# First unit of adjT issued ahead of GpSimd's small operations, with the wait for x dropped, the score weights' product moved and VectorE's early work reordered

## What was changed

GpSimd issues unit 0 before its four memsets and the identity matrix, and no longer waits for the first part of x before the other units. The five small loads on ScalarE's queue are put in another order and given two semaphores instead of one. VectorE takes the statistics of x's last part earlier, normalises two tiles instead of one of chunks 2 and 3, and ScalarE computes the deviations of both these chunks before their features. The product that makes the score weights goes from after `first(1)` to after `second_dense(0)`, from bank 7 to bank 3, and its copy from ahead of all tests to behind test 7. The low parts of the second layer now come after 3, 8, 12 and 16 tests; before, after 4, 9, 14 and 16.

```diff
-    by_dve = (2, 1, 1, 1)
+    by_dve = (2, 1, 2, 2)
...
+            load(0)
             pool.memset(b.eps_sb, EPS).then_inc(s_const, 1)
...
-            load(0)
-            pool.wait_ge(s_x[0], 16)
             for u in range(1, T):
                 load(u)
...
             first_norm(1)
             first_statistics(2)
+            first_statistics(3)
             first_low(1)
             first_norm(2)
-            first_statistics(3)
+            first_norm(3)
             first_low(2)
-            first_norm(3)
             first_low(3)
-            dve.wait_ge(s_wa, 1)
-            dve.tensor_copy(score_w, bank(7)[:, 0:2]).then_inc(s_wac, 1)
-            for u in range(4):
+            for u in range(3):
                 test(u)
             second_low(0)
-            for u in range(4, 9):
+            for u in range(3, 8):
                 test(u)
+            dve.wait_ge(s_wa, 1)
+            dve.tensor_copy(score_w, bank(3)[:, 0:2]).then_inc(s_wac, 1)
             second_low(1)
-            for u in range(9, 14):
+            for u in range(8, 12):
                 test(u)
             second_low(2)
-            for u in range(14, 16):
+            for u in range(12, 16):
                 test(u)
             second_low(3)
...
-            for dst, src in ((b.w0_sb, W0), (b.b0_sb, b0), (b.b0c_sb, b0c), (b.war_sb, W1T), (b.a_sb, a1)):
+            for dst, src in ((b.w0_sb, W0), (b.b0c_sb, b0c)):
                 act.dma_start(dst, src).then_inc(s_ld, 16)
+            for dst, src in ((b.a_sb, a1), (b.war_sb, W1T), (b.b0_sb, b0)):
+                act.dma_start(dst, src).then_inc(s_wld, 16)
...
-            for c in range(C):
+            for c in range(2):
                 first_std(c)
                 first_features(c)
+            first_std(2)
+            first_std(3)
+            first_features(2)
+            first_features(3)
...
             def second_dense(c):
                 pe.wait_ge(s_act1, c + 1)
-                if c == 0:
-                    pe.wait_ge(s_wac, 1)
-                else:
+                if c > 0:
                     pe.wait_ge(s_lo1, c)
...
             first(0)
-            first(1)
-            pe.wait_ge(s_ld, 5 * 16)
-            pe.matmul(bank(7)[:, 0:2], b.war_sb, b.a_sb, start=True, stop=True).then_inc(s_wa, 1)
-            for u in (2, 3, 4):
+            for u in (1, 2, 3, 4):
                 first(u)
             first_dense(0)
             first(5)
             second_dense(0)
+            pe.wait_ge(s_wld, 3 * 16)
+            pe.matmul(bank(3)[:, 0:2], b.war_sb, b.a_sb, start=True, stop=True).then_inc(s_wa, 1)
             first(6)
```

More of the change, by code:

```diff
@@ L236, in build_fast @@
     s_ld = sem("s_first_constants_loaded")
+    s_wld = sem("s_score_weights_loaded")
     s_later = sem("s_second_constants_loaded")
@@ L845, in rows_back @@
                 act.activation(chunk(ub_sb, c), bank(row_bank[c]), ACT.Copy, scale=1.0 - SLOPE).then_inc(s_ubc, 1)
-            for dst, src in ((b.w0_sb, W0), (b.b0_sb, b0), (b.b0c_sb, b0c), (b.war_sb, W1T), (b.a_sb, a1)):
+            for dst, src in ((b.w0_sb, W0), (b.b0c_sb, b0c)):
                 act.dma_start(dst, src).then_inc(s_ld, 16)
+            for dst, src in ((b.a_sb, a1), (b.war_sb, W1T), (b.b0_sb, b0)):
+                act.dma_start(dst, src).then_inc(s_wld, 16)
             act.preload_act_table_set("sqrt_and_others")
             act.wait_ge(s_const, 5)
-            for c in range(C):
+            for c in range(2):
                 first_std(c)
                 first_features(c)
+            first_std(2)
+            first_std(3)
+            first_features(2)
+            first_features(3)
             act.preload_act_table_set("silu_and_others")
-            act.wait_ge(s_ld, 5 * 16)
+            act.wait_ge(s_ld, 2 * 16)
             for c in range(C):
@@ L966, in first_dense @@
             def first_dense(c):
-                pe.wait_ge(s_ld, 5 * 16)
+                pe.wait_ge(s_ld, 2 * 16)
                 pe.wait_ge(s_t1, c + 1)
@@ L987, in second @@
                 pe.wait_ge(s_unit[c * Q + a], 16)
+                if (a, c) == (0, 3):
+                    pe.wait_ge(s_wac, 1)
                 for t in tiles(a):
```

## What the kernel has to compute

```python
h = relu(layernorm(x))
x1 = swish((adj @ h) @ W + b)
x  = x + swish((adj @ x1) @ W + b)
h  = relu(layernorm(x))
XW = h @ W1                                # 128 features
Z1 = leaky_relu((XW @ a_row)[:, None] + (XW @ a_col)[None, :], 0.01)
den = exp(Z1); num = adj @ den
att = where(num != 0, den / num, 0)
x  = x + adj @ (att @ XW)
```

## Where the time went without the edit

| | before |
|---|---|
| time, median of 3 runs | 164.65 us (164.61 to 165.57) |
| the profiled execution: its own time / its span | 164.7 us / 162.8 us |
| TensorE busy | 143.9 us (88%) |
| VectorE busy | 92.6 us (57%) |
| ScalarE busy | 61.1 us (38%) |
| GpSimd busy | 32.9 us (20%) |
| adjT's 16 issues, median from issue to landing | 22.2 us |
| mean granted TensorE clock | 0.998 |

### One profiled run, no edit

How to read it: one execution, slowest core, us unless ns; L and a number is a source line. 1 busy time by engine, 2 the same in 40 slices (tenths; PEclk the granted TensorE clock), 3 DMA queues, 4 the chain that set the end, 5 groups by cost and what they waited for, 6 DMA issues and landing times.

```text
span 162.8 us, 2301 instructions
## 1 busy us (share of the span) xinstructions
PE 143.9 (88%) x833; PEld 112.3 (69%) x833; DVE 92.6 (57%) x246; ACT 61.1 (38%) x117; POOL 32.9 (20%) x60
## 2 busy tenths in 40 slices
PE   0039999999998999999999799799989999999990
PEld 0027868777786788888976436565878889888870
DVE  0786799999999931490536576980577141100331
ACT  2467522021220211533746732797588262000000
POOL 4795000000000303303003166795000000000000
PEclk9999999999999999999999999999999999999999
DMA  4999999999984200000222040303000000000033
GB/s 114 328 422 421 419 415 408 419 419 413 423 323 146 115 4 0 0 2 0 63 70 64 2 129 18 97 0 80 24 0 0 4 0 0 0 0 0 2 133 137
DMA packets 7489, 22.84 MB, mean 140 GB/s; under 512 B 1051, under 2 KB 3772, under 8 KB 5298
## 3 DMA queue, kind: packets, MB, share of 16 engines
q0 software_dynamic: 3040, 17.94, 29.3%
q1 hardware_dynamic: 3856, 4.58, 9.2%
q10 hardware_dynamic: 578, 0.13, 0.5%
HBM read 20.69 MB, written 2.10 MB: 140 GB/s over the span
## 4 chain that ended last, share of the span: by engine, by line
PE 56%; DVE 28%; ACT 6%; issue 3%; DMA 2%; POOL 1%; DVEq 0%; ACTq 0%; POOLq 0%
DVE odd L506 20%; PE psB L1235 9%; PE psB L1236 9%; PE psA L992 8%; PE psA L993 8%; PE psB L1220 3%; PE psA L1220 3%; PE psB L1075 3%; DMA x_sb<-x 2%; PE psB L1182 2%; ACT h_sb L785 2%; DVE lo L481 2%; PE psA L1196 1%; ACT hi L790 1%; PE psA L1197 1%
## 5 line engine op out<-in xcount | busy, mean ns | idle before, releaser
L961 PE MATMUL psB<-at_r,hi 128*128 128x512 f32 x64 | 27.9, 436 | 11.2 <-DMA at_r<-adjT 11.1
L506 DVE SCALAR_TENSOR_TENSOR odd<-at_r 128x2048 bf16<-128x2048 f32 x16 | 36.6, 2289 | 1.3
L992 PE MATMUL psA<-at_r,hi 128*128 128x512 f32 x64 | 26.2, 409 | 0.6 <-DVE lo L496 0.6
L962 PE MATMUL psB<-at_r,lo 128*128 128x512 f32 x64 | 26.1, 408 | 0.0
L1235 PE MATMUL psB<-at_r,y_hi 128*128 128x512 f32 x64 | 25.2, 394 | 0.0
L993 PE MATMUL psA<-at_r,lo 128*128 128x512 f32 x64 | 25.0, 391 | 0.0
L1236 PE MATMUL psB<-at_r,y_lo 128*128 128x512 f32 x64 | 24.9, 390 | 0.0
L961 PEld LDWEIGHTS psB<-at_r,hi 128*128 128x128 f32 x64 | 12.8, 201 | 15.8 <-DMA at_r<-adjT 13.0
L962 PEld LDWEIGHTS psB<-at_r,lo 128*128 128x128 f32 x64 | 12.8, 199 | 2.8 <-issue 0.2
L992 PEld LDWEIGHTS psA<-at_r,hi 128*128 128x128 f32 x64 | 12.0, 188 | 3.5 <-DVE lo L496 1.0
L993 PEld LDWEIGHTS psA<-at_r,lo 128*128 128x128 f32 x64 | 12.1, 188 | 2.4 <-issue 0.2
(11 more groups left out here) (205 smaller groups left out, 218.9 us busy)
## 6 DMA issues: line engine op xcount, KB each, us to landing
at_r<-adjT POOLq DMA_DIRECT2D x16, 1024.0 KB, 22.2
x_sb<-x SPq DMA_DIRECT2D x4, 256.0 KB, 5.0
rt_sb<-xT SPq DMA_DIRECT2D x1, 1024.0 KB, 4.7
outT<-rt_sb SPq DMA_DIRECT2D x4, 256.0 KB, 2.6
rows<-xw_all SPq DMA_DIRECT2D x3, 256.0 KB, 2.3
rows<-xw_all SPq DMA_DIRECT2D x2, 128.0 KB, 1.8
pattern_r<-pattern POOLq DMA_DIRECT2D x1, 256.0 KB, 3.0
plan_sb<-plan SPq DMA_DIRECT2D x1, 246.5 KB, 10.0
```

The source lines that it names most:

```text
L506: dve.scalar_tensor_tensor(odd, tile, 0.5, tile, ALU.is_gt, ALU.not_equal, accum_out=b.odd_sb[:, u:u + 1]).then_inc(s_odd, 1)
L961: pe.matmul(bank(4 + c % 2), hi0[:, t, :], rhs, start=(t == 0), stop=False)
L962: mm = pe.matmul(bank(4 + c % 2), lo0[:, t, :], rhs, start=False, stop=(t == T - 1))
L992: pe.matmul(bank(c), hi1[:, t, :], rhs, start=(t == 0), stop=False)
```

## Forecast, written ahead of the run

The prediction took TensorE's nearly unbroken run from about 11 us to 86 us as what bounds the kernel. Its terms, 1.0 + 0.57 - 0.8, gave about 0.8 us gained, so 163.9 us, range 162.7 to 165.0 us.

## Measured

Run time went up by 1.0%.

The changed kernel takes 166.34 us (median of 17 runs, 165.63 to 168.18) against 164.65 us before (164.53 to 165.57): a ratio of 1.0102, with a 95% interval of 1.0082 to 1.0121. The run of 168.18 us counts as slow and is not in the ratio. The kernel is about 1% slower, and its runs spread over 2.5 us instead of 1.

The account below looks back on a forecast made before the run.

Parts of the forecast that it names:

- The hole in the transfers between 2 and 5 us is filled and unit 0 comes earlier: Start of adjT's stream: earlier issues bring TensorE's start and the units behind it forward, taken as 1.0 us gained.
- x lands about 0.5 us later: Early loads: x shares the engines with adjT, so the first low part limits the start gain to about 1.2 us.
- The strongest way to the other side: Start: x held up 2 us or more by adjT, first norm slides, TensorE starts later; about 166 us, chance 0.04.
- The wait of 0.57 us for chunk 2's low part goes: Second layer, TensorE at 53.07 us: chunk 2's low part comes after 12 unit tests instead of 14, gaining 0.57 us.
- Thirteen tests between the first and the last low part: Second layer: tests of 2.4 us from 27.9 us; last low part near 60.9 us, asked for at 60.0, costing 0.8 us.
- The score weights' product changes place only: Score weights' product, moved on TensorE: claimed to change place only, with no term in the sum.

## Review

### Why the prediction was wrong

The forecast was 163.9 us with a range of 162.7 to 165.0 us; 166.34 us was measured, and the kernel became about 1% slower.

The main cause is an early issue meeting a reordered wait. Issuing unit 0 of adjT 0.64 us earlier (1.27 instead of 1.91 us) makes x's last part usable only at 13.6 us, and the new order has VectorE take the statistics of that part before the second low part, whose input was ready at 11.39 us. TensorE then waits 1.79 us at unit 1, and in the profiled execution it runs on at about half its pace for a further 6 us. Two runs show that it takes both. With unit 0 alone put back behind the memsets the kernel took 164.62 us. With the norm's order alone put back it took 164.91 us, at a ratio of 1.0008 to the kernel before, though x's last part was still late (13.45 us). A third run names the line: with only the second low part moved ahead of the last statistics it took 165.23 us, which is 1.1 of the 1.7 us lost; the rest of the new order still makes TensorE wait 1.18 us, at unit 2.

The steps one by one:

- The hole in the transfers between 2 and 5 us is filled and unit 0 comes earlier, 1.0 us gained: wrong, and this was the term that the sum stood on. TensorE did begin 0.86 us earlier, though no run ties that to the early issue: with GpSimd's order of before put back it began at 10.09 us, just as early. But between 2 and 5 us the DMA engines were busier (share 0.91 instead of 0.82) and moved no more (210 instead of 213 GB/s). Unit 3 landed at 18.41 us against 18.42 us before, and the last unit at 50.45 against 49.93 us. An earlier first unit only moves the wait: with the norm's order put back TensorE began 1.02 us earlier, waited three times before 21 us (0.39, 0.54 and 0.27 us) and reached unit 4 only 0.16 us earlier. The prediction carried the gain of the first unit through the whole stream, where unit 4 was already being waited for before the change (0.21 us). It also took the run of TensorE's work as what set the time. In the kernel before, the chain that ended last ran on VectorE, through the unit tests from 18.06 us to chunk 2's low part at 52.33 us; TensorE's early work was not in it, and by this reading a gain there alone would only have made the 0.57 us wait for that low part longer.
- x lands about 0.5 us later: wrong in the part that matters. The first part landed as before (VectorE used it at 4.76 us, 4.77 us before). The last one took 11.5 us from issue to landing, where the slowest part took 7.8 us before. The prediction followed the first part alone.
- The reordering of the layer norm was not priced at all. It puts a wait for the latest part of x ahead of work that TensorE needs at 13.9 us; that is the step left out, a term put at nothing without a reason. The strongest way to the other side named was close in kind (x held up, the norm's chain late, about 166 us), but it had the whole chain slide and TensorE start late, and was given 1 chance in 25. What slid was the second low part and those behind it, after a wait that needn't have stood there, and TensorE started earlier; that the figure of 166 us came near the 166.34 us measured is in part luck.
- The wait of 0.57 us for chunk 2's low part goes: right, no wait for it is left in any profile with the new places of the tests.
- Thirteen tests between the first and the last low part make a new wait of about 0.8 us: right in kind and near in size, 1.16 us in the changed kernel, 0.59 us with GpSimd's order of before put back. The forecast counted the thirteen tests from 27.9 us, while chunk 0's low part began at 30.23 us, as its high part came late from TensorE. It also explains why every delay before it counts in full. In all six profiles with thirteen tests between them the span is 135.8 to 135.9 us longer than the moment at which chunk 0's low part begins, so 1 us late there is 1 us late at the end (in five of the six TensorE waits for chunk 3's low part; with the norm's order of before it comes to it just as it is ready). With twelve, as before, the difference is 135.3 to 135.4 us, so from chunk 0's low part on the new places cost about 0.5 us; that this low part can begin one test earlier is not in that number. With the old places alone put back into the changed kernel nothing came back (166.37 us), as the early stall was untouched.
- The score weights' product changes place only: no run took it alone. It lies in the kernel that, with GpSimd's order of before, took 164.12 us, a ratio of 0.9960 (0.9950 to 0.9970), so the new place, the new order of the small loads and the other moves on these engines together cost nothing; what each is worth stays open.

TensorE's pace after the stall probably makes the spread. In the changed kernel's profile fourteen more matmuls start 0.43 us apart, until 21.7 us; where only the wait for x was put back the stall was equally long (1.78 us), but the matmuls behind it were 0.23 us apart at once, and the span was 2.2 us shorter (163.9 against 166.1 us); 14 x 0.2 us is 2.8 us. A third profile lies between: with the tests' old places, a stall of 2.14 us was followed by eight such matmuls (span 164.5 us). The profile's granted clock reads 1.00 in both stretches and does not tell them apart; the ratio of nearly 2 between the two paces is that of TensorE's two levels, 1.2 and 2.4 GHz. The Trainium skill, "TensorE: Matmul & The Clock Gate", section "Wait — 56ns, not 53.3ns?", gives 426.7 ns from start to start for 512 columns at the lower level and 215.7 ns at the upper; the trace agrees for the lower (0.43 us) and has 0.23 us for the upper. The three executions took 168.01, 165.75 and 166.38 us. Of the changed kernel's 17 runs eight lie between 165.63 and 166.07 us, near the one with no slow matmul behind the stall, and the others between 166.34 and 168.18 us; that the pace explains this is an inference from three profiles. The spreads only partly support it: 0.4 us without the stall at unit 1 (norm's order back, and one line moved), but 1.4 us with unit 0's place alone back, which has no such stall either. At the start, too, the quicker pace came at different moments: after 6 matmuls with the norm's order back (12.98 us), after 9 in the kernel before (15.30 us), after 12 with unit 0's place back (16.75 us). Single profiles of the early stretch are therefore comparable only to about 1 us.

The DMA side is shown only as cause and effect: with nothing else changed, moving unit 0's issue back brought x's slowest part from 11.5 us between issue and landing to 8.6 us. In all profiles, unit 0's issue at 1.27 us goes with a last part of x after 13 us (five profiles), at 1.91 us with one that VectorE found ready at 11.2 us (two profiles) or 12.6 us (the kernel before). The Trainium skill, "DMA: Bandwidth & Descriptors", section "Queues, rings and completion order", says that each DMA engine takes turns between its queues packet by packet, and the section "Issuing engines are not separate DMA queues" that transfers from all issuing engines interleave on the same 16 engines. A last part of x that suffers when unit 0's rows come in ahead of it is compatible with that. Why 0.64 us of advance costs that part 2.9 us stays open; no run here shows the turns themselves.

### What to carry to other kernels

An earlier bulk load is worth only what the later transfers that are waited for win; check when those units land, not the first, and compare the bytes moved, not the busy share. Ask which engine the chain that ended last runs on: here it was VectorE, while TensorE looked nearly unbroken. Look at where each small transfer that shares the DMA engines lands, the last one above all, before a wait for it is moved ahead of other work in an engine's order: that work will come as late as the transfer does. When one part of a change brings bulk traffic forward and another assumes small loads on time, try the parts one by one; here everything but GpSimd's part was worth 0.4%, and with it the kernel lost 1%.

### What the runs showed of the hardware

A 1 MB load issued by GpSimd 0.64 us earlier left the first of four 256 KB loads of another queue about where it was (used at 4.76 us, 4.90 us with the later issue) and delayed the slowest from 8.6 to 11.5 us after its issue; holding back the fifteen loads behind it until 4.80 us did not help (11.4 us). The busy share of the DMA engines did not tell what they moved: 0.91 with 210 GB/s from 2 to 5 us, against 0.82 with 213 GB/s in the kernel before. And a wait of 1.8 us in TensorE, 3.8 us after its first matmul, was followed by 6 us more at the lower pace or by none, in kernels that are the same on that engine; after one of 2.14 us the pace was up for three matmuls and then down for eight.
